# Cosine attention prepared with tokens on partitions, and the norm copies of ScalarE in another order

## What was changed

The norm's copies (`keep`) are issued ahead of the root of the same group instead of behind its centring, in all six norms. The preparation of the cosine attention becomes a stage of its own, `stage_mqa_cosine`; the other two attentions keep theirs, moved to a function. In the new stage a job is a tile of 128 tokens with all 16 heads (128 x 1024), tokens on partitions, 16 jobs. ScalarE squares it, VectorE sums each head along the free axis, the root and the reciprocal are of 128 x 16, and VectorE writes unit queries. TensorE turns them (eight transposes of 128 x 128), and the turned tile is cut into halves and stored, now in rows of 512 bytes, where a row had 2048 bytes; 4 cut buffers of 8 KB a partition stand for 8 of 4 KB. Both learned scales and the factor 8 are put into the keys. Keys are normed with tokens on partitions too, and the multiplication of the null key into the query weights goes to GpSimd. The queries of the loop's first four units are loaded behind the last store.

Of the diff, the removed code is what the listing above shows in `stage_mqa`; `stage_mqa_queries`, which is the old code without its cosine branches, and the buffers of the new stage are left out.

```diff
--- before.py
+++ after.py
@@ -863,14 +863,14 @@
 
             for g in range(NG):
                 tiles = slice(4 * g, 4 * g + 4)
+                if g >= 2:
+                    keep(g - 2)
                 act.wait_ge(varied, g + 1)
                 nc.scalar.activation(k.std[:, tiles], k.std[:, tiles], ACT.Sqrt).then_inc(rooted, 1)
                 act.wait_ge(shifted, g + 1)
                 for t in range(4 * g, 4 * g + 4):
                     nc.scalar.activation(dst[:, t, :], src[:, t, :], ACT.Identity, bias=k.nmean[:, t:t + 1],
                                          scale=k.rstd[:, t:t + 1]).then_inc(centred, 1)
-                if g >= 2:
-                    keep(g - 2)
             keep(NG - 2)
             keep(NG - 1)
 
@@ -1341,6 +1341,385 @@
     return steps
 
...
+def stage_mqa_cosine(nc, m, d, name, q):
...
+    with nc.Block() as block:
+        @block.sync
+        def _(sp):
+            sp.dma_start(nb_row[:, :], q.null_bias.rearrange("(a n) -> a n", a=1).broadcast_to([P, HEADS])).then_inc(nb_loaded, 16)
+            for t in range(NT):
+                i = t % len(cut)
+                sp.wait_ge(lows, t + 1)
+                for which in range(2):
+                    sp.dma_start(d["mqa_q"][which, :, t * P:(t + 1) * P].rearrange("(a p) n -> p a n", p=P),
+                                 cut[i][:, which, :, :]).then_inc(q.stored[i], 16)
+            for u in range(Q_SLOTS):
+                q.load_queries(sp, u)
+
+        @block.gpsimd
+        def _(pool):
+            nc.gpsimd.memset(K1[HD:P, :], 0.0).then_inc(cleared, 1)
+            pool.wait_ge(cleared, 1)
+            pool.wait_ge(nulled, 7)
+            nc.gpsimd.tensor_tensor(q.wn[:, :, :], q.wq_all[:, :, :].rearrange("p c (h w) -> p (c h) w", w=HD),
+                                    nk[:, :].unsqueeze(1).broadcast_to([P, DC * HEADS, HD]), ALU.mult).then_inc(gained, 1)
+
+        @block.tensor
+        def _(pe):
+            pe.wait_ge(q.loaded, q.n_loads)
+            for t in range(NT):
+                if t >= 2:
+                    pe.wait_ge(k_taken, t - 1)
+                for c in range(DC):
+                    last = nc.tensor.matmul(m.O[t % 2][:, 0:2 * HD], m.XT[:, c, t * P:(t + 1) * P], q.wkv[:, c, :],
+                                            start=(c == 0), stop=(c == DC - 1))
+                last.then_inc(projected, 1)
+
+            def turn_queries(t):
+                pe.wait_ge(united, t + 1)
+                if t >= 1:
+                    pe.wait_ge(highs, t)
+                    pe.wait_ge(lows, t)
+                for pair in range(PAIRS):
+                    last = nc.tensor.transpose(m.T2[:, pair * P:(pair + 1) * P], unit[t % 2][:, pair * P:(pair + 1) * P], m.ident[:, :])
+                last.then_inc(turned, 1)
+
+            def turn_keys(g):
+                if g == 0:
+                    pe.wait_ge(k_united, 1)
+                    pe.wait_ge(k_taken, NT)
+                if g >= 2:
+                    pe.wait_ge(k_kept, g - 1)
+                for t in range(4):
+                    last = nc.tensor.transpose(m.O[g % 2][0:HD, t * P:(t + 1) * P], k_rows[:, 4 * g + t, :], m.ident[:, :])
+                last.then_inc(k_turned, 1)
+
+            def null_scores(g):
+                if g == 0:
+                    pe.wait_ge(weighed, 1)
+                    pe.wait_ge(k_kept, NG)
+                else:
+                    pe.wait_ge(null_kept, g)
+                for c in range(DC):
+                    last = nc.tensor.matmul(m.O[0][0:HEADS, :], W0[:, c, :], m.XT[:, c, g * GRP:(g + 1) * GRP],
+                                            start=(c == 0), stop=(c == DC - 1))
+                last.then_inc(null_made, 1)
+
+            for t in range(NT):
+                if t >= 2:
+                    pe.wait_ge(united, t - 1)
+                for half in range(2):
+                    for c in range(DC):
+                        last = nc.tensor.matmul(m.S[t % 2][:, half * GRP:(half + 1) * GRP], m.XT[:, c, t * P:(t + 1) * P],
+                                                q.wq_all[:, c, half * GRP:(half + 1) * GRP], start=(c == 0), stop=(c == DC - 1))
+                last.then_inc(made, 1)
+                if t >= 1:
+                    turn_queries(t - 1)
+                if KEYS_AT <= t < KEYS_AT + NG:
+                    turn_keys(t - KEYS_AT)
+                if NULLS_AT <= t < NULLS_AT + NG:
+                    null_scores(t - NULLS_AT)
+            turn_queries(NT - 1)
+            pe.wait_ge(null_kept, NG)
+            for t in range(NT):
+                last = nc.tensor.matmul(null_bank[:, t, :], null_t[:, t * P:(t + 1) * P], m.ident[0:HEADS, 0:HEADS],
+                                        start=True, stop=True)
+            last.then_inc(null_turned, 1)
+
+        @block.scalar
+        def _(act):
+            for t in range(NT):
+                act.wait_ge(v_taken, t + 1)
+                nc.scalar.copy(k_rows[:, t, :], m.O[t % 2][:, 0:HD]).then_inc(k_taken, 1)
+            act.wait_ge(k_taken, NT)
+            nc.scalar.activation(k_sq[:, :, :], k_rows[:, :, :], ACT.Square).then_inc(k_squared, 1)
+            act.wait_ge(nulled, 2)
+            nc.scalar.activation(q.tiny[:, 1:2], q.tiny[:, 0:1], ACT.Sqrt).then_inc(null_rooted, 1)
+            act.wait_ge(k_summed, 1)
+            nc.scalar.activation(k_len[:, :], k_len[:, :], ACT.Sqrt).then_inc(k_rooted, 1)
+
+            def cut_high(t):
+                act.wait_ge(turned, t + 1)
+                if t >= len(cut):
+                    act.wait_ge(q.stored[t % len(cut)], 32 * (t // len(cut)))
+                nc.scalar.copy(r32(cut[t % len(cut)][:, 0, :, :]).rearrange("p a n -> p (a n)"), m.T2[:, :]).then_inc(highs, 1)
+
+            def keep_keys(g):
+                act.wait_ge(k_turned, g + 1)
+                nc.scalar.activation(KW[:, g * GRP:(g + 1) * GRP], m.O[g % 2][0:HD, :], ACT.Identity, scale=gain[:, 0:1]).then_inc(k_kept, 1)
+
+            for t in range(NT):
+                act.wait_ge(made, t + 1)
+                if t >= 2:
+                    act.wait_ge(summed, t - 1)
+                nc.scalar.activation(sq[t % 2][:, :], m.S[t % 2][:, :], ACT.Square).then_inc(squared, 1)
+                if t >= 1:
+                    cut_high(t - 1)
+                act.wait_ge(summed, t + 1)
+                nc.scalar.activation(q_len[:, t, :], q_len[:, t, :], ACT.Sqrt).then_inc(rooted, 1)
+                if KEYS_AT <= t < KEYS_AT + NG:
+                    if t == KEYS_AT:
+                        act.wait_ge(weighed, 1)
+                    keep_keys(t - KEYS_AT)
+                if t == KEYS_AT + NG:
+                    act.wait_ge(k_kept, NG)
+                    nc.scalar.copy(r32(K2[0:HD, :]), KW[:, :]).then_inc(k_cut, 1)
+                if t == KEYS_AT + NG + 2:
+                    act.wait_ge(k_cut, 2)
+                    nc.scalar.copy(r32(K1[0:HD, :]), K2[0:HD, :]).then_inc(k_cut, 1)
+                if NULLS_AT <= t < NULLS_AT + NG:
+                    g = t - NULLS_AT
+                    act.wait_ge(null_made, g + 1)
+                    nc.scalar.copy(null_t[:, g * GRP:(g + 1) * GRP], m.O[0][0:HEADS, :]).then_inc(null_kept, 1)
+            cut_high(NT - 1)
+
+        @block.vector
+        def _(dve):
+            dve.wait_ge(q.loaded, q.n_loads)
+            for t in range(NT):
+                dve.wait_ge(projected, t + 1)
+                nc.vector.tensor_tensor(V[:, t, :], m.O[t % 2][:, HD:2 * HD], q.nv_row[:, :], ALU.subtract).then_inc(v_taken, 1)
+
+            nc.vector.tensor_tensor(q.nk2[:, :], nk[:, :], nk[:, :], ALU.mult).then_inc(nulled, 1)
+            dve.wait_ge(nulled, 1)
+            nc.vector.tensor_reduce(q.tiny[:, 0:1], q.nk2[:, :], AX.X, ALU.add).then_inc(nulled, 1)
+            nc.vector.scalar_tensor_tensor(nk[:, :], nk[:, :], 8.0, q.ks_row[:, :], ALU.mult, ALU.mult).then_inc(nulled, 1)
+            dve.wait_ge(k_squared, 1)
+            nc.vector.tensor_reduce(k_len[:, :], k_sq[:, :, :], AX.X, ALU.add).then_inc(k_summed, 1)
+            dve.wait_ge(nulled, 3)
+            nc.vector.tensor_tensor(nk[:, :], nk[:, :], q.qs_row[:, :], ALU.mult).then_inc(nulled, 1)
+            dve.wait_ge(null_rooted, 1)
+            nc.vector.tensor_scalar(q.tiny[:, 1:2], q.tiny[:, 1:2], 1e-12, None, ALU.max).then_inc(nulled, 1)
+            dve.wait_ge(nulled, 5)
+            nc.vector.reciprocal(q.tiny[:, 2:3], q.tiny[:, 1:2]).then_inc(nulled, 1)
+            dve.wait_ge(nulled, 6)
+            nc.vector.tensor_scalar(nk[:, :], nk[:, :], q.tiny[:, 2:3], None, ALU.mult).then_inc(nulled, 1)
+            dve.wait_ge(k_rooted, 1)
+            nc.vector.tensor_scalar(k_inv[:, :], k_len[:, :], 1e-12, None, ALU.max).then_inc(k_steps, 1)
+            dve.wait_ge(k_steps, 1)
+            nc.vector.reciprocal(k_inv[:, :], k_inv[:, :]).then_inc(k_steps, 1)
+            dve.wait_ge(k_steps, 2)
```

(225 more changed lines are left out.)

328 lines of the change are left out of this document (55 added, 273 removed).

## The program it belongs to

```python
def _L1_cond_ref(x, mask, g_norm, Wq, Wkv, q_scale, k_scale, null_kv, null_attn_bias, ...):
    xn = ln(x, g_norm)
    q = (xn @ Wq).reshape(b, n, HEADS, DIM_HEAD).transpose(0, 2, 1, 3)
    kv = xn @ Wkv
    k, v = (kv[..., :DIM_HEAD], kv[..., DIM_HEAD:])
    ...                                   # null key and value put in front
    q = l2norm(q) * q_scale
    k = l2norm(k) * k_scale
    sim = jnp.einsum('bhid,bjd->bhij', q, k) * SCALE
    ...                                   # distance bias, masks
    attn = jax.nn.softmax(sim, axis=-1)
    out = jnp.einsum('bhij,bjd->bhid', attn, v)
    ...
    return ln(out @ Wout, g_out)
```

## Baseline

| what | before |
|---|---|
| median of 3 runs | 3480.68 us (3479.48 to 3484.33) |
| profiled execution, its own time | 3474.07 us |
| span of that execution | 3472.4 us |
| busy PE / DVE / ACT / POOL | 3121.6 / 1963.2 / 1565.1 / 290.9 us |
| busy share PE / DVE / ACT / POOL | 90% / 57% / 45% / 8% |
| mean granted TensorE clock | 0.943 |
| DMA | 293.70 MB, mean 85 GB/s |

### One profiled run, no edit

How to read it: one execution, slowest core, us unless ns; L and a number is a source line. 1 busy time by engine, 2 the same in 40 slices (tenths; PEclk the granted TensorE clock), 3 DMA queues, 4 the chain that set the end, 5 groups by cost and what they waited for, 6 DMA issues and landing times. The chain is left out here.

```text
span 3472.4 us, 50397 instructions
## 1 busy us (share of the span) xinstructions
PE 3121.6 (90%) x17344; PEld 2114.4 (61%) x17346; DVE 1963.2 (57%) x4663; ACT 1565.1 (45%) x3744; POOL 290.9 (8%) x609
## 2 busy tenths in 40 slices
PE   7999799989999998846879999988899999969996
PEld 5555566554777777432237777775467777746664
DVE  3556455445776766865457777734467777542223
ACT  1110455534666661633336666623356666413332
POOL 0003000000111100000000000000011111002222
PEclk8998899999999999878979999999899999979998
DMA  1008344027444431010252222101653535331112
GB/s 38 18 14 169 42 51 51 2 84 220 139 134 137 133 96 37 1 29 1 79 171 68 80 68 80 42 19 34 190 162 121 154 119 156 119 135 36 34 34 88
DMA packets 208730, 293.70 MB, mean 85 GB/s; under 512 B 25357, under 2 KB 145421, under 8 KB 208352
## 3 DMA queue, kind: packets, MB, share of 16 engines
q1 hardware_dynamic: 204746, 280.38, 29.1%
q0 software_dynamic: 3744, 10.23, 0.9%
HBM read 222.00 MB, written 68.10 MB: 84 GB/s over the span
## 5 line engine op out<-in xcount | busy, mean ns | idle before, releaser
L1981 ACT ACTIVATE cond_p<-cond_p,cond_negm 128x128 f32<-128x128 f32 (+7 forms) x768 | 593.1, 775 | 414.3 <-DVE cond_negm L2012 413.5
L1962 PE MATMUL ps_o<-cond_pt,cond_v 128*64 128x256 f32 (+1 forms) x3840 | 479.3, 371 | 5.3 <-DVE attn_out L2048 0.5
L1940 PE MATMUL ps_s<-cond_k_high,cond_q_high 128*128 128x512 f32 (+3 forms) x1152 | 441.3, 389 | 10.3 <-DVE cond_negm L2012 7.5
L2012 DVE CUSTOM_DVE_ANT_0 cond_p<-ps_s,cond_side,cond_null_scores 128x128 f32<-128x128 f32 (+7 forms) x512 | 403.9, 812 | 30.7 <-PE ps_s L1942 24.7
L1942 PE MATMUL ps_s<-cond_k_both,cond_q_both 128*128 128x512 f32 (+3 forms) x1152 | 388.6, 350 | 0.0
L1952 PE MATMUL ps_t<-ident,cond_p 128*128 128x128 f32 x2304 | 349.6, 281 | 6.8 <-ACT cond_pt L1986 4.8
L1962 PEld LDWEIGHTS ps_o<-cond_pt,cond_v 128*64 128x64 f32 x3840 | 237.7, 136 | 168.3 <-issue 70.9
L1952 PEld LDWEIGHTS ps_t<-ident,cond_p 128*128 128x128 f32 x2304 | 250.4, 141 | 106.4 <-issue 77.5
L1179 ACT ACTIVATE attn_pt<-ps_t 128x512 f32<-128x512 f32 (+3 forms) x384 | 172.7, 490 | 251.0 <-PE ps_t L1140 196.4
L1940 PEld LDWEIGHTS ps_s<-cond_k_high,cond_q_high 128*128 128x128 f32 x1152 | 220.9, 192 | 43.6 <-DVE cond_negm L2012 20.4
L2020 DVE COPY cond_pt<-ps_t 128x512 f32<-128x512 f32 (+1 forms) x240 | 140.3, 585 | 167.5 <-PE ps_t L1952 165.8
(11 more groups left out here) (417 smaller groups left out, 4842.0 us busy)
## 6 DMA issues: line engine op xcount, KB each, us to landing
mqa_q_halves<-cond_q_cut SPq DMA_DIRECT2D x96, 512.0 KB, 6.2
cond_q_both<-mqa_q_halves SPq DMA_DIRECT2D x384, 128.0 KB, 3.3
cond_q_high<-mqa_q_halves SPq DMA_DIRECT2D x192, 128.0 KB, 3.0
cond_side<-in_fside_16xSxS SPq DMA_DIRECT2D x32, 512.0 KB, 6.9
moe_experts<-in_L_ffn_W SPq DMA_DIRECT2D x16, 1024.0 KB, 12.3
cond_side<-in_fside_16xSxS SPq DMA_DIRECT2D x32, 448.0 KB, 5.6
cond_side<-in_fside_16xSxS SPq DMA_DIRECT2D x32, 384.0 KB, 5.2
cond_side<-in_fside_16xSxS SPq DMA_DIRECT2D x32, 320.0 KB, 4.7
```

Of the source, the lines that this page charges most:

```text
L1940: nc.tensor.matmul(m.S[k % 2][:, lo:hi], c32(a.Q1[i][:, h, s * P:(s + 1) * P]), c32(a.K1[:, keys]), start=True, stop=False)
L1962: last = nc.tensor.matmul(sums[u % ON][h * HD:(h + 1) * HD, s0 * P:2 * P], a.V[:, b * QB + kb, :], PT[c % PT_SLOTS][:, (2 * h + s0) * P:(h ...
L1981: nc.scalar.activation(p, p, ACT.Exp, bias=negm[u % SMALL][:, r:r + 1], scale=-1.0, accum_out=rsum[u % SMALL][:, r:r + 1]).then_inc(exped, 1)
L2012: nc.vector.tensor_tensor_reduce(out=probs(u, r, 0, q + 1), in0=m.S[k % 2][:, 0:L], in1=toep_back(u, h, L) if cosine else a.side[h][:, SID ...
```

## Expected

The prediction took PE's order to pace the old cosine preparation and a ring of dependences the new one. Preparation 51 us less (163 us) plus norms 15 us: 66 us less, 3415 us, range 3393 to 3442 us in 8 of 10 cases.

## Timing with the edit

Run time went down by 2.7%.

The changed kernel takes 3383.98 us (median of 4 runs, 3380.34 to 3392.30) where the kernel before takes 3480.08 us (4 runs), a ratio of 0.9729 (95% interval 0.9704 to 0.9754): 96 us less between the medians, 94 us by the ratio. The forecast was 3415 us with a range from 3393 us, so the direction was right and the gain larger than the range allowed.

What follows compares the result with a forecast made beforehand.

Steps and rivals of the forecast that it cites:

- The norms: Six norms: copies ahead of the root remove most of turning's 50.5 us of waits, 2.5 us each, 15 us.
- What leaves and comes on PE: Cosine preparation: sums and spreads leave PE, the spreads alone being 42.9 us; transposes come in, eight taking 1.94 us.
- The price of the transposes: New cosine preparation: eight transposes take 1.94 us, and the turn of each tile was counted as 2.2 us.
- The ring of dependences: New cosine preparation: each 128-token tile passes turn, high half, low half, then bound, reciprocal and unit queries, some 6.7 us.
- the projection fits beside it: New cosine preparation: projection, square and the sum of 1.15 us fit beside each tile's round of some 6.7 us.
- The size of the step: New cosine preparation: turn 2.2, high half 1.1, low half 1.3, bound to unit queries 1.6, with passing some 6.7 us.
- The whole term: New cosine preparation: sixteen tiles 107 us, plus 7 us for lower clock and 8 us for keys and null scores.
- The head: Cosine preparation ahead of the first tile: keys, values and the null weights, estimated at 23 us.
- The tail: End of the cosine preparation: it stays near its 18 us.
- What bounds the kernel: Old cosine preparation, 213.9 us: PE's order sets the pace, busy 178.2 us, while DVE and ACT have room.
- The way to the other side: Cosine preparation's 512-byte-row stores: at 13 us a tile four cut buffers fill, stage about 260 us, 3512 us; slower 0.04.

## Looking back

### Why the prediction was right in direction and wrong in size

**The measured outcome.** The change made the kernel 94 to 96 us faster, to 3383.98 us, and 80.9 us of that is the new preparation of the cosine attention: with it alone the kernel took 3397.06 us. The main cause is that the old preparation had two limits of its own and the change takes away both. Up to the first unit queries, a chain through VectorE's reciprocals of 512 columns held PE, whose instructions run in order, and no query could be normed before all keys and 12 projections of queries. That window went from 79.3 to 26.0 us. Behind it, PE's stream of projections, sums and spreads set the pace (104.78 us busy of 114.5 us); that window went from 114.5 to 83.0 us. Shown by runs: plain copies for the eight reciprocals (which leaves the inversion out) took 33.2 us from the old preparation, cheaper sums and spreads 24.5 us, both together 60.2 us of the 81.3 us. That the rest comes from the order, in which the first tile waits for no other tile of queries, is read from the traces and was not isolated. With the reciprocals gone, PE was busy for 60.73 of the 61.4 us ahead of the first unit queries; in the new order it has 18.41 us of work there, in 26.0 us.

**The norms: right.** The prediction counted 2.5 us in each of six norms, 15 us, for copies ahead of the root. With that order alone the kernel took 3464.84 us, 13.1 us less, and turning waited 15.9 us for copies instead of 50.5 us.

**What leaves and comes on PE: right.** Sums and spreads leave, transposes come in at 19.0 us for all 128. The price of the transposes was wrong, as below.

**The ring of dependences: right as a mechanism.** The prediction said that each tile goes round from the turn over the high half, the low half and the unit queries back to the turn. The timeline after shows one round, with each start at most 0.05 us behind the end that it waits for:

```profile
1642.98 1.09 PE L1554 MATMUL ps_t<-ident,cond_q_unit 128*128 128x128 f32 x8
...
1644.11 1.01 ACT L1615 CAST cond_q_cut<-ps_t 128x1024 fp32r<-128x1024 f32 x1 [0.19 <-PE ps_t L1554]
...
1645.15 1.22 DVE L59 TENSOR_TENSOR cond_q_cut<-ps_t,cond_q_cut 128x1024 fp32r<-128x1024 f32 x1
...
1646.30 0.16 DVE L1681 TENSOR_SCALAR cond_q_len<-cond_q_len 128x16 f32<-128x16 f32 x1
1646.49 0.25 DVE L1683 RECIPROCAL cond_q_inv<-cond_q_len 128x16 f32<-128x16 f32 x1
1646.78 1.23 DVE L1687 TENSOR_TENSOR cond_q_unit<-ps_s,cond_q_inv 128x1024 f32<-128x1024 f32 x1
...
1648.06 1.09 PE L1554 MATMUL ps_t<-ident,cond_q_unit 128*128 128x128 f32 x8
```

With the transposes issued twice, the step grew by 0.87 us, all that the transposes had grown by, also in a tile where PE waited 0.55 us for the unit queries, so they do lie on the ring.

The ring did not set every step. The prediction said that the projection fits beside it. In the four tiles with null scores it does not: PE never pauses there (first row: a window of 25.60 us, in which PE is busy for 25.60 us, at a granted clock of 1.00), and the step is 6.3 us.

```profile
1662.00:1687.60 25.60, 25.60 (x83) 11.33 (x81) 17.94 (x22) 11.98 (x16) 0.00 (x0) 1.00 0.56 164
```

```profile
1664.61 1.04 PE L1554 MATMUL ps_t<-ident,cond_q_unit 128*128 128x128 f32 x8
1665.57 1.89 PE L1574 MATMUL ps_o<-feat,cond_w_null 128*16 128x512 f32 x4
1667.39 3.70 PE L1583 MATMUL ps_s<-cond_wq_all,feat 128*128 128x512 f32 x8
1670.93 1.04 PE L1554 MATMUL ps_t<-ident,cond_q_unit 128*128 128x128 f32 x8
```

**The size of the step: the term that failed.** The prediction took 6.7 us a tile and 16 of them; the step is 5.08 us (1642.98 to 1648.06). Four parts of the ring, by their starts: the turn takes 1.13 us and not 2.2, the high half 1.04 us and not 1.1, the low half 1.15 us and not 1.3, and bound, reciprocal and unit queries 1.76 us and not 1.6. The prediction's 0.5 us for passing between engines, on top of these four, had almost nothing to pay for. Its two prices for the halves are a little under twice the rows of 512 columns that it names (624 and 685 ns, so 1.25 and 1.37 us), and the new instructions were shorter still, 1.01 and 1.22 us. Two thirds of the 1.6 us a round are the turn: its price came from a row of eight transposes of 1.94 us in a norm, with 0.3 us more put on top, and around that row the granted clock is 0.50, the lower of the two levels. In the new loop the clock is 1.00 in the steady part, and eight take 1.09 us.

```profile
2438.60:2440.60 2.00, 1.98 (x9) 2.00 (x10) 0.00 (x0) 0.35 (x1) 0.00 (x0) 0.50 0.17 67
```

```profile
1641.70:1662.00 20.30, 19.40 (x73) 9.51 (x72) 15.94 (x20) 12.42 (x16) 0.00 (x0) 1.00 0.72 207
```

The first window is around that row of the kernel before, the second in the new loop; the granted clock is the third number from the end.

The whole term was 122 us: 107 us for sixteen rounds, 7 us for a lower clock, 8 us for keys and null scores. It measured 88.6 us, from the first unit queries to the end of the last low half, so it was 33 us too large. Fifteen steps of 5.08 us are 76.2 us and the last round took 5.6 us, together 81.8 us where 107 us stood: 25 of the 33 us are the size of the step. The rest, 6.8 us, is the difference between these fifteen steps and the 83.0 us from the first to the last unit queries. The four steps with null scores are 5.0 us of it, and the first step is 1.3 us longer, where eight transposes took 1.97 us and a projection 4.81 us instead of 3.60 us. The tiles that also turn keys have the same step of 5.08 us, so keys cost nothing. The head went the other way: 26.0 us, where 23 us were forecast without a row. The tail behind the last low half took 18.0 us, as forecast. Together the preparation took 132.6 us where 163 us were forecast, and that is 30 of the 31 us between 3415 us and the measured time.

```profile
1619.80:1708.40 88.60, 79.53 (x284) 41.29 (x284) 65.80 (x83) 40.67 (x55) 0.00 (x0) 0.94 0.62 178
1708.40:1726.40 18.00, 5.81 (x26) 5.44 (x26) 0.85 (x2) 1.28 (x1) 0.00 (x0) 0.50 0.91 229
```

**What bounds the kernel: half right.** The prediction said that PE's order set the pace of the old preparation, while VectorE had room. It had room on average, but its eight reciprocals, 3.34 us each, lay on the path, five in the first window and three behind it: as plain copies, which leaves the inversion out, they gave 29 us of the kernel's time. The prediction named only the 15.3 us in which spreads wait for them. A reciprocal of 512 columns takes 3341 ns and a plain copy of the same columns 0.42 us. The Trainium skill, "VectorE: DVE Perf Modes", section "First, the fixed hardware budget", has the reciprocal as an iterated divide with a repeat count of 8. The trace agrees in so far as these two numbers stand about eight to one; no run here shows the divide itself. The new order has reciprocals of 128 x 16, 0.25 us each, 16 of them.

**The way to the other side: did not come.** The prediction feared that rows of 512 bytes would fill the four cut buffers. ScalarE's high halves waited 15.4 us in all, and all of it for the transposes. A store of 512 KB landed in 4.6 us in the median, where it took 3.9 us with rows of 2048 bytes. A tile has two of them, and with four buffers a buffer is written again only four steps of 5.08 us later.

### What to carry to other kernels

Take the price of a matmul or a transpose from a row at the granted clock that the new stretch will have: the same eight transposes were 1.94 us at 0.50 and 1.09 us at 1.00, and on a ring that error is multiplied by the number of rounds. Add up the in-order queue's own work in each kind of round as well: here it set four of the sixteen. An engine with a low busy share can still hold a stretch, where an in-order queue stands behind its long instructions; look at each window by itself, and at what comes ahead of the first useful result. Where a length is needed for each row, sums along the free axis leave roots and reciprocals of 16 columns instead of 512.

### What the runs showed of the hardware

Two things were not expected. A multiplication of 128 x 1024 on VectorE with both inputs in SBUF took 5.34 us while GpSimd multiplied 128 x 2048:

```profile
1609.04 4.51 POOL L1534 TENSOR_TENSOR cond_wq_null<-cond_wq_all,cond_nk 128x2048 f32<-128x2048 f32 x1 [13.47 <-DVE cond_nk L1666]
1609.29 5.34 DVE L1672 TENSOR_TENSOR cond_k_rows<-cond_k_rows,cond_k_inv 128x1024 f32<-128x1024 f32 x1
```

The same shape with the large input from PSUM took 1.22 us. And the kernel before did GpSimd's multiplication on VectorE, with GpSimd idle, twice the columns with both inputs in SBUF in 2.29 us:

```profile
1609.09 2.29 DVE L1697 TENSOR_TENSOR cond_wq_null<-cond_wq_all,cond_nk 128x2048 f32<-128x2048 f32 x1
```

GpSimd ended at 1613.55 us, and VectorE 1.08 us later. The Trainium skill, "GPSIMD Engine Reference", section "1. Specifications", has the two share their SBUF interfaces, with contention when VectorE has two SBUF inputs; the trace agrees, with these two rows. VectorE's slow multiplication lies in the head, where the first tile's sum waits behind it, and no run here took it away.

And the engines pass work on with almost no gap: the start of the low half lay 0.03 us behind the listed end of the high half, and the bound began 0.07 us ahead of the listed end of the low half. In the old preparation the lower clock also came with PE's pauses: without the long reciprocals the mean clock rose from 0.92 to 1.00 in the first window and from 0.84 to 0.91 in the second.
